# A two-layer graph network with feed-forward layers: GpSimd's fetches of edge scores held to 40 chunks ahead of the chunk taken

## The diff under test

GpSimd waits, ahead of the fetch of chunk n, until VectorE has taken n - 40 chunks. No wait is made for the first 41 chunks.

```diff
+EL_LEAD = 40
...
             pool.wait_ge(el_stored, 16)
             for n in range(NE):
+                at_least(pool, taken, n - EL_LEAD)
                 q.indirect_dma_start(
                     out=g.edge_el[:, n, :], out_offset=None, in_=g.el,
                     in_offset=bass.IndirectOffsetOnAxis(ap=g.src[:, n:n + 1], axis=0),
```

## What the kernel has to compute

```python
def _L1_gnn_ref(h, W, a_l, a_r, src, dst):
    z = jnp.einsum('ni,hif->nhf', h, W)
    el = jnp.einsum('nhf,hf->nh', z, a_l)
    er = jnp.einsum('nhf,hf->nh', z, a_r)
    e = jax.nn.leaky_relu(el[src] + er[dst], NEG_SLOPE)
    m = jax.ops.segment_max(e, dst, num_segments=N)
    ex = jnp.exp(e - m[dst])
    s = jax.ops.segment_sum(ex, dst, num_segments=N)
    alpha = ex / s[dst]
    out = jax.ops.segment_sum(alpha[:, :, None] * z[src], dst, num_segments=N)
    return out.reshape(N, HEADS * OUT_FEAT)
```

## Baseline

| what | us |
|---|---|
| median of 3 runs | 3426.36 |
| lowest and highest | 3422.85, 3426.89 |
| the profiled execution's own time | 3417.09 |
| its span | 3415.1 |
| TensorE busy | 2743.4 (80%) |
| VectorE busy | 2437.6 (71%) |
| ScalarE busy | 1672.9 (49%) |
| GpSimd busy | 1665.0 (49%) |

### One profiled run, no edit

The page is one execution under the profiler, slowest core; times in us unless marked ns, Lnnn a source line. Parts: engine busy times, 40 slices in busy tenths (PEclk is TensorE's granted clock), DMA queues, the critical chain, the costliest instruction groups (busy, mean ns, idle before and its releaser), DMA issues. The chain is left out here.

```text
span 3415.1 us, 49827 instructions
## 1 busy us (share of the span) xinstructions
PE 2743.4 (80%) x13389; PEld 2146.2 (63%) x13389; DVE 2437.6 (71%) x5315; ACT 1672.9 (49%) x3377; POOL 1665.0 (49%) x1473
## 2 busy tenths in 40 slices
PE   4999699999979962111179998999999969689997
PEld 3888544444457741010067776888888868578886
DVE  8557699999976740000068787999999988667776
ACT  3565533333345330000034434999999955356665
POOL 2788567666646547777600001555555533124433
PEclk9999899999999985555589999999999989789999
DMA  4433699999920400000000002988888865478886
GB/s 169 113 90 103 208 349 346 345 346 348 342 77 25 149 8 2 8 2 2 8 19 19 25 26 82 309 306 308 309 307 309 302 226 188 170 226 230 229 234 166
DMA packets 197471, 600.30 MB, mean 176 GB/s; under 512 B 42764, under 2 KB 52355, under 8 KB 196175
## 3 DMA queue, kind: packets, MB, share of 16 engines
q0 software_dynamic: 135040, 429.23, 39.5%
q1 hardware_dynamic: 62286, 169.29, 14.1%
HBM read 513.25 MB, written 84.95 MB: 175 GB/s over the span
## 5 line engine op out<-in xcount | busy, mean ns | idle before, releaser
L662 POOL DMA_INDIRECT g_rows<-z_rows,edge_src x704 | 721.1, 1024 | 888.8 <-POOLq L155 416.3
L1377 DVE TENSOR_REDUCE t_largest<-t_masked 128x4 f32<-128x512 f32 x352 | 234.5, 685 | 414.5 <-DMA edge_list<-payload,row_i 256.5
L1214 PE MATMUL t_masked<-t_never,t_apart 128*128 128x512 f32 x352 | 156.6, 445 | 363.4 <-issue 261.5
L1510 PE MATMUL g_sums<-g_rows,g_share 128*128 128x256 f32 x1760 | 445.9, 388 | 1.2 <-issue 0.7
L1130 POOL DMA_INDIRECT shared<-el_rows,edge_src x352 | 353.1, 1003 | 187.8 <-issue 115.2
L703 ACT ACTIVATE g_scaled_hi<-g_rows,edge_weight_sorted 128x1024 fp32r<-128x1024 f32 x176 | 202.6, 1151 | 355.5 <-DMA g_rows<-z_rows,edge_src 349.2
L717 PE MATMUL g_sums<-g_rows,g_share 128*128 128x512 f32 x704 | 333.3, 596 | 21.1 <-DMA g_rows<-z_rows,edge_src 21.1
L1510 PEld LDWEIGHTS g_sums<-g_rows,g_share 128*128 128x128 f32 x1760 | 309.0, 191 | 34.6 <-issue 1.1
L1214 PEld LDWEIGHTS t_masked<-t_never,t_apart 128*128 128x128 f32 x352 | 70.6, 201 | 405.2 <-issue 350.0
L330 POOL DMA_INDIRECT edge_list<-payload,row_i x196 | 260.8, 1330 | 126.0 <-issue 116.5
L738 DVE SCALAR_TENSOR_TENSOR g_scaled_lo<-g_rows,edge_weight_sorted,g_scaled_hi 128x1024 fp32r<-128x1024 f32 x176 | 225.5, 1281 | 48.6 <-ACT g_scaled_hi L703 31.3
(11 more groups left out here) (407 smaller groups left out, 7536.1 us busy)
## 6 DMA issues: line engine op xcount, KB each, us to landing
e_raw<-in_L_ffn_rw_dram SPq DMA_DIRECT2D x28, 1024.0 KB
g_rows<-z_rows,edge_src POOLq DMA_INDIRECT x704
g_place_of<-place_rows SPq DMA_DIRECT2D x44, 256.0 KB
z_rows<-z_zout SPq DMA_DIRECT2D x20, 512.0 KB
x_rows<-x_all SPq DMA_DIRECT2D x20, 512.0 KB
z_rows<-t_zout SPq DMA_DIRECT2D x20, 512.0 KB
s_x<-x_rows SPq DMA_DIRECT2D x20, 512.0 KB
xn_rows<-s_rows SPq DMA_DIRECT2D x10, 1024.0 KB
```

Source lines behind the costliest of these rows:

```text
L662: pool.indirect_dma_start(out=r.rows[:, slot, :], out_offset=None, in_=table, in_offset=bass.IndirectOffsetOnAxis(ap=g.src[:, i * GT + q:i ...
L1214: t.matmul(masked[:, n % 3, :], apart[:, n % 8, :], never[:].rearrange("p h n -> p (h n)"), start=True, stop=False)
L1377: v.tensor_reduce(largest[:, q, :], masked[:, n % 3, :].rearrange("p (h n) -> p h n", h=HEADS), AX.X, ALU.max).then_inc(taken, 1)
L1510: t.matmul(sums[:, it.buf(2), h // 2, h % 2 * HF:(h % 2 + 1) * HF], share[:, it.buf(2), n, :], r.rows[:, it.buf(4) * GT + q, h * HF:(h + 1 ...
```

## Measured

Run time went down by 7.6%.

The changed kernel takes 3161.22 us (median of 3 runs, 3158.8 to 3174.12), against 3426.36 us before: the ratio is 0.9244, with a 95% interval of 0.9225 to 0.9263. The profiled execution of after is the slowest of its three (3174.12 us, span 3172.0).

The account below looks back on a forecast made before the run. The stage was taken as bound by GpSimd's unbroken fetches making mask signals late. Last take at 1290 + 352 x 1.4 = 1783 us against 2113, 330 us less, gave 3095 us, range 3050 to 3240.

Parts of the forecast that it names:

- the word of the masks: In the stage, the signal that a mask is ready comes late: mask done by 1592 us, next take at 1601.
- the sum: Last take at 1290 + 352 x 1.4 = 1783 us, against 2113 before: 330 us less.
- the first 41 fetches: Start of the stage: these stay as they are, ending near 1286 us; VectorE's first take comes about 1290 us.
- settle at 1.4 us for each chunk: After the first take, takes and fetches settle near the slower of 1.26 and 1.33 us, plus some lateness: 1.4 us.
- a moderately spaced stream does no harm: In the first stage GpSimd's operations are 1.6 us apart and TensorE is still busy 99.77 of 100 us.
- a single fetch in flight: Slower case, chance 0.04: lateness belongs to any fetch in flight; takes stay 16.7 us apart, kernel needs some 8200 us.
- The milder rival: Lateness comes with every single fetch: a take costs about 1.33 + 1.0 us, gain some 50 us; no chance given.
- the wait adds no path: GpSimd's new wait delays nothing, since a batch's last fetch is issued 18 takes before its split; no size given.

Follow-up runs that it names:

- the one whose fetches were evenly 1.58 us apart: The kernel before with a GpSimd memset of a spare 128x256 tile and a wait for its end behind each fetch, no cap; 3124.62 us against 3423.18.

## Review

### Why the prediction was right, and where its sum was off

**The main cause.** GpSimd issued its small fetches 1.26 to 1.33 us apart without a break, and for as long as it did, the signals by which TensorE tells VectorE and ScalarE that something is ready came tens of microseconds late: from the fourth chunk on VectorE took a mask 34 to 60 us after TensorE had ended it. From 1240 to 1690 us VectorE got 27 of 352 chunks done. The change caps the lead, so that GpSimd rests 164.1 us between fetches; the stretch from the first fetch to the last take shrank from 881.2 to 621.5 us, and the kernel by 265 us. That the spacing is what counts is shown by the kernel before with a memset by GpSimd behind each fetch and no cap: with a memset of 8 columns, which puts the fetches 1.35 us apart, it took 3375.13 us, and with one of 128 columns and otherwise the same instructions, 1.45 us apart, 3082.16 us. With a lead of 160 instead of 40 the changed kernel took 3258.36 us, since about 120 more fetches go out unbroken.

**That the stage is bound by what GpSimd's fetches do to the others, by the word of the masks, and not by bandwidth: right.** With only 64 of the 128 rows fetched each time, the kernel before took 3421.3 us, and with at most four fetches in flight 3423.59 us, both against 3423.18.

**That the word of a mask comes some 9 us late, since a mask was done by 1592 us and the next take started at 1601: misread.** TensorE is up to three masks ahead of VectorE, and that take was of an older mask, which had ended at 1566.70, 34.3 us before. The mask of 1592 was taken at 1626.20. No term of the sum rests on the 9 us, and that the masks' signals are what is late holds.

**That the first 41 fetches would go out as before and the first take come at their end, about 1290 us: right in number, and partly by luck.** It came at 1305.0 us, 60.6 us after the first fetch; I had reckoned 59 us. The fetches began 13 us later in that trace, before the changed code. But with a lead of 160 instead of 40 chunks, where fetches still go out unbroken at that time, the first take came 62.0 us after the first fetch too (70.9 in the kernel before). What GpSimd's rest changes is seen only from the second take on: it follows 1.7 us behind the first with the cap of 40, and 10.5 us behind it with that of 160.

**That takes and fetches would settle at 1.4 us for each chunk: the term that was mis-sized.** It was 1.60 us: (1865.9 - 1305.0) / 351. Over 351 chunks that is 70 us, nearly all that lies between the 330 us forecast and the 265 us measured. I took the pair to settle at an even pace. They don't: when GpSimd has been held, it catches up with a run of fetches at the old 1.26 us. The end of one such run in the profile after (timeline: start, duration, engine, line, operation, idle time before it):

```profile
1513.84 0.95 POOL L1132 DMA_INDIRECT shared<-el_rows,edge_src  x1 [0.30 <-issue]
...
1513.95 0.40 PE L1218 MATMUL t_masked<-t_el_rows,t_pick 128*128 128x512 f32 x1
...
1515.09 0.95 POOL L1132 DMA_INDIRECT shared<-el_rows,edge_src  x1 [0.31 <-issue]
1515.12 0.40 PE L1218 MATMUL t_masked<-t_el_rows,t_pick 128*128 128x512 f32 x1
1515.38 0.69 DVE L1379 TENSOR_REDUCE t_largest<-t_masked 128x4 f32<-128x512 f32 x1 [1.17 <-PE t_masked L1218]
...
1516.35 0.95 POOL L1132 DMA_INDIRECT shared<-el_rows,edge_src  x1 [0.30 <-DVE t_largest L1379]
...
1519.00 0.69 DVE L1379 TENSOR_REDUCE t_largest<-t_masked 128x4 f32<-128x512 f32 x1 [2.43 <-PE t_masked L1218]
...
1519.96 0.95 POOL L1132 DMA_INDIRECT shared<-el_rows,edge_src  x1 [2.66 <-DVE t_largest L1379]
```

The run is eight fetches, from 1507.53 to 1516.35 us. The mask that ends at 1514.35 is taken 1.0 us later, that of 1515.52 only 3.5 us later, and then GpSimd itself stands for 2.66 us, as it waits for that take. That the bursts are what the 0.2 us for each chunk goes to is read from such stretches; no run kept the cap and took only the bursts away. In this one the lateness builds up and is gone after the rest. VectorE waited 112.3 us for masks in this kernel, and 33.9 us in the one whose fetches were evenly 1.58 us apart. Evenly spaced at 1.45 us the takes came every 1.457 us ((1774.5 - 1263.1) / 351), close to the 1.4 that I had put into the sum.

**That a moderately spaced stream does no harm, read from the first stage: right.** I had seen scatters 1.6 us apart on average there, with TensorE busy 99.77 of 100 us; from 229 to 235 us they are 1.49 us apart. For the small fetches the runs put the bound between 1.35 and 1.45 us.

**That the lateness does not belong to a single fetch in flight: right**, or the cap would have made the kernel several times slower. The milder rival, a cost of 1.0 us with every single fetch and so 2.33 us for a take, falls too, with takes 1.60 us apart; its gain of some 50 us was wrongly added up, as 1290 + 352 x 2.33 = 2110 us is only 3 us less than 2113. **That the wait adds no path: no run parts it from the rest**, but with the cap the part behind the last take is 1306.1 us long, 1302.7 before, and VectorE's largest wait in the stage is for masks, not for scores.

**What stays open.** Which part of a fetch TensorE's signals wait for. It is there for each fetch, whatever its rows. If it holds something up for a fixed time, that time lies between 1.35 and 1.45 us, an estimate from these spacings. With 64 rows as with 128 a fetch makes 32 packets, and these aren't cleared. One candidate is the fetch's own increments of its semaphore: if 16 of them go one by one, the bound of 1.35 to 1.45 us is 84 to 91 ns for each, an estimate from these spacings. The Trainium skill, page "DMA: Bandwidth & Descriptors", section "Anatomy of one DMA — SWDGE (gpsimd) path", puts a semaphore update at about 100 ns, and in another sentence calls the write itself nearly free, about one cycle; no run here measures one. A fetch with fewer increments or fewer packets wasn't tried. It is also open why TensorE's signals suffer and those of VectorE and ScalarE don't.

### What to carry to other kernels

Where several engines idle together beside an unbroken stream of small DMAs from GpSimd, with little moved and a releaser that had long been done, look at the time from fetch to fetch and measure how late the signals of each engine come. Pair each signal with its own waiter by counting: where an engine runs several buffers ahead, the next start behind a signal may belong to an older one. Spread such a stream evenly; here 1.45 us from fetch to fetch was enough, and 1.35 was not. A cap on the lead helps, but lets the stream run in bursts. The cheapest test is a filler of two sizes behind each DMA: if the smaller one leaves the kernel slow and the larger makes it fast, the spacing is the cause.

### What the runs showed of the hardware

- Indirect fetches of four floats for each of 128 partitions, issued by GpSimd 1.26 to 1.33 us apart, made TensorE's signals to VectorE and ScalarE late, those of the masks by 34 to 60 us, while VectorE's to TensorE and ScalarE's to VectorE came within 0.15 us.
- The bound is sharp: 1.35 us from fetch to fetch was too close (3375.13 us), 1.45 us was not (3082.16 us); the kernel with fetches 1.26 us apart took 3415.59 us beside them.
- The number of rows did not matter: with 64 rows instead of 128 a fetch moved half the bytes in as many packets (32) and took GpSimd 917 ns instead of 952, and the stage was as slow (3421.3 against 3423.18 us).
- More work on GpSimd made the kernel faster by 333 us (3415.59 to 3082.16): a memset of 128x128 behind each of 352 fetches.
